# Attention phase of a language-model tower: order of TensorE's work in a superstep, and the PSUM bank of the expert ranks

## The chip, the cores and the metric

The kernel runs on one core of one Trainium2 chip. The metric is the device time of one execution in microseconds (us). All times below are of that one core.

## The reference, cut to what matters

The program is a small tower: token features, then one block of linear attention with a mixture of experts behind it, then a soft mixture of experts. The change touches the first block only. For 8192 tokens of 256 numbers it computes, with `rmsnorm` ahead and 16 heads of 16:

```
q = phi(rope(x Wq + bq));  k = phi(rope(x Wk + bk));  v = x Wv + bv;  g = sigmoid(x Wg + bg)
per chunk of 64 tokens:  S += k^T v;  Z += sum(k);  out = g * (q S) / (q Z + 1e-6)
x = x + out Wo + bo
probs = softmax(rmsnorm(x) router_W + router_b);  the 2 largest of 8 experts per token
rank of a token in its expert = number of earlier tokens that chose it; beyond 1280 it is dropped
```

`phi` is `elu + 1`. Tokens are copied ("dispatched") to the row that expert and rank give, and the expert phase reads them there.

## The kernel before, in words

`attention_phase` handles 64 tiles of 128 tokens in a software pipeline of 80 supersteps. In superstep i each engine runs its own `step(i, u)`, a fixed order written out by hand, on tiles of several ages: a = i is read, a1 = i-1 is normalised, b = i-2 is projected to q, k, v and gate, c = i-3 goes through the state, d = i-4 gets its output product, e = i-5 is prepared for the router. Engines meet through semaphores only, and each runs its list strictly in the order of the text.

TensorE's list in a step (L359 to L447): state product of the first 64 tokens of c (`kv`, L354); the transposes of `xa`, the normalised rows of b, into the bank `p_xt` (L368); the transposes of the attention output of d into `p_tr` (L374) and of the queries of c into `p_num` (L380); the state product of the second 64 tokens; in odd steps the router's logits of two tiles into `p_tok` (L390), which wait for `rread`; the query and key product, one bias matmul and six of 512 columns (`project`, L395 and L132), into `p_qk`; queries times state (L409); the feature product of a into `p_tok` (L418); transposes of `xr` of e into `p_xt` (L424); the value and gate product; the output product (L432); and in nine of the steps the ranks of a batch of tokens (L442, L444), also into `p_tok`. These last wait for `norm1` of this very step, since ScalarE's L526 reads the feature product from the same bank. A batch is 8 tiles (the last two 4). Its routing runs on VectorE over several steps: logits shifted (L775), the first expert chosen, the second chosen (L796 and L780 to L784), picks added up (L804), ranks read and added (L813, L814, which ends with `rread`), rows made.

ScalarE's list (L465 to L531) copies the transposes: `xaT_hi` (L471), `atT_hi` (L475), `qT` (L479); scales `xr` (L484) once GpSimd has its factor; makes `xln` (L495), its sum of squares (L498) and `xa` (L503), each with a factor from GpSimd; copies `xrT` (L507); makes the two halves of `phi` (L513, L516); copies values and gate out of PSUM (L520, L521); normalises the feature product (`n1`, L526); sums the squares of `x1` (L531).

VectorE's list (L656 to L755): masks the state of the first half (`bd`, L666), makes the low parts `xaT_lo` (L676) and `atT_lo` (L680), statistics of the residual (L669, L670), masks the second half, does what routing is due (`route_logits`, L769, in odd steps, waits for the logits), and only behind it the rotary step on the query and key product (L713 to L721), the statistics of the feature product (L728, L734), the attention output (L742), `ph` (L749) and `x1` (L755).

GpSimd's list (L552 to L591): factor of the second norm (L548, L543, L550, behind L670); factor of `xa` (L543, behind L498); from step 19 on two indirect DMAs that dispatch one tile (L572); factor of the first norm (L548, L543, L550, behind L734); gain and shift of `n1` (L584, L585); factor of `xr` (L543); and the residual sum (L591).

Of the kernel before, what the change touches and what calls it, by code (L numbers as in the profile page):

```python
# [15 lines left out]
ALU = mybir.AluOpType  # L16
# [120 lines left out]
def attention_phase(nc, io, feat_dram, xd_dram, yd_dram, res, gates, rows):  # L137
# [4 lines left out]
    with ExitStack() as ctx:  # L142
# [180 lines left out]
        def _(pe):  # L323
# [35 lines left out]
            def step(i, u):  # L359
# [3 lines left out]
                if has(b):  # L363
                    pe.wait_ge(S["xa"], b + 1)
                    wait(pe, S["xaT_lo"], b)
                    wait(pe, S["xrT"], b - 3)
                    for k in range(DH):
                        mm = pe.transpose(p_xt[:, k * P:(k + 1) * P], xa[:, (u - 2) % 2, k * P:(k + 1) * P], ident)  # L368
                    mm.then_inc(S["xaT"], 1)
                if has(d):  # L370
                    pe.wait_ge(S["att"], d + 1)
                    wait(pe, S["atT_lo"], d)
                    for k in range(DH):
                        mm = pe.transpose(p_tr[:, k * P:(k + 1) * P], att[:, u % 2, k * P:(k + 1) * P], ident)  # L374
                    mm.then_inc(S["atT"], 1)
                if has(c):
# [5 lines left out]
                    kv(c, (u - 3) % 4, 1)  # L382
                if pair_at(a) is not None:
                    wait(pe, S["rread"], ranked_until(a - 1))
# [8 lines left out]
                def project(q, bank, done):  # L393
                    c0 = q * 2 * D
                    pe.matmul(bank[:], ones_r[:], bias_hl[:, c0:c0 + 2 * D], start=True, stop=False)  # L395
                    split_product(pe, bank[:], [(xaT_hi[:, k, :], xaT_lo[:, k, :], w_hi[:, k, c0:c0 + 2 * D],
                                                 w_lo[:, k, c0:c0 + 2 * D]) for k in range(DH)],
                                  first=False).then_inc(S[done], 1)
                if has(b):
                    pe.wait_ge(S["xaT_lo"], b + 1)  # L400
                    pe.wait_ge(S["xaT_hi"], b + 1)
                    wait(pe, S["rope_read"], b)
                    project(0, p_qk, "qk")
# [9 lines left out]
                if has(a):  # L413
# [3 lines left out]
                    wait(pe, S["rread"], ranked_until(a - 1))  # L417
# [17 lines left out]
                if batch_at(i, PICKED) is not None:  # L435
# [3 lines left out]
                    wait(pe, S["norm1"], min(a + 1, NT))  # L439
                    wait(pe, S["lcopy"], pairs_until(a))  # L440
                    o, end = D + 2 * N_EXP, D + 2 * N_EXP + (n + 1) * N_EXP
# [155 lines left out]
        def _(dve):  # L597
# [58 lines left out]
            def step(i, u):  # L656
# [15 lines left out]
                if has(c):  # L672
                    masked_state(0)
# [1176 lines left out]
```

## Time and profile before

| what | us |
|---|---|
| median of 3 runs | 2928.43 |
| range of them | 2927.92 to 2931.36 |
| time of the profiled execution | 2932.36 |
| span of its profile | 2930.6 |
| TensorE busy (share of the span) | 2563.0 (87%) |
| GpSimd busy in the span | 1517.8 (52%) |

The profiled execution took 3.93 us more than the median. Its span leaves out 1.76 us around the profiled instructions. In the profile PE is TensorE's matmuls, PEld its weight loads, DVE is VectorE, ACT is ScalarE, POOL is GpSimd. Supersteps of the attention phase lie between about 75 and 820 us of the span. A clock of 1.0 in the rows is 2.4 GHz of TensorE, 0.5 is 1.2 GHz.

### The profile page before, as it was taken

The page shows a single profiled execution, that of the slowest core. Times are in us where ns is not written, and L with a number is a line of the kernel's source. Part 1 is how long each engine was busy: PE and PEld are TensorE (multiplying, and loading weights), DVE is VectorE, ACT ScalarE, POOL GpSimd, SP SyncE. Part 2 cuts the span into 40 slices and gives each one's busy share as a digit, 9 for nine tenths or more (in the row PEclk, how much of TensorE's full clock was granted, in tenths as well). Part 3 has the DMA queues.
Part 4 walks back from the last instruction along what each step waited for, and adds up shares of the span by engine and source line. Part 5 has one row for each costly group of instructions (what it writes and reads, how often), then busy time and mean ns, then how long its engine had stood idle before and what let it go on. Part 6 is the DMA issues. An engine that isn't in the chain of part 4 may idle for free. (4 is left out here: it accounts for less than half of the span.)

```text
span 2930.6 us, 43465 instructions
## 1 busy us (share of the span) xinstructions
PE 2563.0 (87%) x14839; PEld 2024.5 (69%) x14839; DVE 2086.3 (71%) x3542; ACT 1177.1 (40%) x2316; POOL 1517.8 (52%) x1629
## 2 busy tenths in 40 slices
PE   0799888988819999995599999999999589999999
PEld 0566666666619999995365555555555279999999
DVE  6576666666626665563599999999986567777775
ACT  0565555555404333331233333333332145555554
POOL 0555666666551222221567666766754135555556
PEclk9898888888859999997799999999999589999999
DMA  9000000000023222211223232323322854444441
GB/s 245 5 4 13 27 26 19 14 14 13 10 61 94 75 79 86 87 51 53 72 97 105 96 105 101 107 92 104 105 90 80 251 175 138 137 130 140 134 131 58
DMA packets 169005, 250.57 MB, mean 85 GB/s; under 512 B 33812, under 2 KB 83506, under 8 KB 168282
## 3 DMA queue, kind: packets, MB, share of 16 engines
q1 hardware_dynamic: 142904, 201.88, 21.0%
q0 software_dynamic: 15488, 35.49, 4.2%
q10 hardware_dynamic: 10402, 10.49, 1.1%
q8 instruction: 120, 1.97, 0.3%
q14 instruction: 91, 0.75, 0.1%
HBM read 141.04 MB, written 115.34 MB: 87 GB/s over the span
## 5 line engine op out<-in xcount | busy, mean ns | idle before, releaser
L1260 PE MATMUL disp_a<-disp_w,disp_xn 128*128 128x512 f32 x1024 | 461.6, 593 | 3.9 <-DVE slots_acc L1422 2.2
L1729 POOL TENSOR_TENSOR comb_c_lo<-comb_cc,comb_c_hi 128x512 fp32r<-128x512 f32 x256 | 330.2, 1293 | 252.2 <-ACT comb_c_hi L1706 240.0
L1297 ACT ACTIVATE disp_w<-disp_w 128x1024 f32<-128x1024 f32 x128 | 135.6, 1060 | 535.6 <-DVE disp_w L1399 535.6
L1260 PEld LDWEIGHTS disp_a<-disp_w,disp_xn 128*128 128x128 f32 x1024 | 193.4, 189 | 202.4 <-issue 181.7
L1682 PE MATMUL comb_y<-all_hi,comb_c_hi 128*128 128x256 f32 x1024 | 297.9, 291 | 4.2 <-POOL comb_c_lo L1729 4.2
L1682 PE MATMUL comb_y<-all_hi,comb_c_lo 128*128 128x256 f32 x1024 | 290.4, 284 | 0.0
L1682 PE MATMUL comb_y<-all_lo,comb_c_hi 128*128 128x256 f32 x1024 | 290.3, 283 | 0.0
L1327 POOL TENSOR_TENSOR disp_halves<-disp_w 128x512 f32<-128x512 f32 x128 | 165.4, 1292 | 197.4 <-ACT disp_w L1297 196.9
L1718 ACT ACTIVATE comb_e<-comb_l 128x512 f32<-128x512 f32 x256 | 153.0, 598 | 264.6 <-PE comb_l L1666 264.1
L132 PE MATMUL disp_l<-all_hi,disp_xT_hi 128*128 128x512 f32 x512 | 238.3, 465 | 16.1 <-ACT disp_lb L1299 15.9
L1332 POOL TENSOR_TENSOR disp_w<-disp_w,disp_ru 128x1024 f32<-128x1024 f32 x128 | 248.5, 1942 | 5.4 <-DVE disp_ru L1410 5.4
L1757 DVE TENSOR_TENSOR comb_s<-comb_s,comb_e 128x512 f32<-128x512 f32 x224 | 156.2, 697 | 110.4 <-ACT comb_e L1718 107.4
L1682 PEld LDWEIGHTS comb_y<-all_lo,comb_c_hi 128*128 128x128 f32 x1024 | 196.1, 191 | 12.6 <-issue 3.6
L132 PE MATMUL disp_l<-all_hi,disp_xT_lo 128*128 128x512 f32 x512 | 203.4, 397 | 0.0
L132 PE MATMUL disp_l<-all_lo,disp_xT_hi 128*128 128x512 f32 x512 | 203.2, 397 | 0.0
L1682 PEld LDWEIGHTS comb_y<-all_hi,comb_c_hi 128*128 128x128 f32 x1024 | 196.9, 192 | 8.6 <-POOL comb_c_lo L1729 4.7
L1682 PEld LDWEIGHTS comb_y<-all_hi,comb_c_lo 128*128 128x128 f32 x1024 | 196.9, 192 | 0.0
L1394 DVE TENSOR_REDUCE disp_mb<-disp_l 128x32 f32<-128x1024 f32 x128 | 154.2, 1204 | 45.0 <-PE disp_l L132 44.3
L132 PE MATMUL moe_ph<-moe_xT_hi,moe_w_hi 128*128 128x256 f32 x640 | 183.5, 287 | 0.0
L1312 POOL DMA_INDIRECT disp_yb<-scratch_expert_rows,all_rows x128 | 132.2, 1033 | 98.1 <-DVE all_res L1364 39.9
L1014 ACT ACTIVATE moe_hid<-moe_ph,moe_b 128x256 f32<-128x256 f32 x320 | 152.2, 476 | 74.2 <-PE moe_ph L132 72.9
L132 PE MATMUL moe_ph<-moe_xT_lo,moe_w_hi 128*128 128x256 f32 x640 | 180.2, 282 | 0.0
(261 smaller groups left out, 7237.0 us busy)
## 6 DMA issues: line engine op xcount, KB each, us to landing
scratch_logits<-disp_lb SPq DMA_DIRECT2D x128, 512.0 KB, 2.7
comb_lt<-scratch_logits SPq DMA_DIRECT2D x64, 1024.0 KB, 5.1
moe_raw<-L_attn_W SPq DMA_DIRECT2D x16, 1024.0 KB, 6.9
sexp_ew<-L_ffn_expert_w SPq DMA_DIRECT2D x64, 256.0 KB, 3.7
scratch_dispatched<-att_zero ACTq DMA_DIRECT2D x10, 1024.0 KB
moe_xrow<-scratch_dispatched SPq DMA_DIRECT2D x40, 256.0 KB, 4.4
scratch_expert_rows<-moe_y POOLq DMA_DIRECT2D x40, 256.0 KB, 3.0
out<-all_res SPq DMA_DIRECT2D x16, 512.0 KB, 7.0
```

Of the source, the lines that this page charges most:

```text
L132: mm = pe.matmul(out, lhs, rhs, start=first and i == 0, stop=last and i == n - 1)
L1014: act.activation(hid[:, m, :], p_h[m % 4][:, 0:R], ACT.Gelu, bias=b1[:, ep, m:m + 1]).then_inc(S["gelu"], 1)
L1260: mm = pe.matmul(p_a[bank % 3][:], xn[:, g % 2, 2 * m + a, h * (P + 1):h * (P + 1) + P], w[:, k % RING, a * QS:(a + 1) * QS], start=m == 0 ...
L1297: act.activation(w[:, k % RING], w[:, k % RING], ACT.Exp).then_inc(S["e"], 1)
L1312: pool.indirect_dma_start(yb[:, a, c, :], None, yd_dram, bass.IndirectOffsetOnAxis(ap=rows[:, c, 2 * n + a:2 * n + a + 1], axis=0), bounds ...
L1327: pool.tensor_tensor(halves[:, k % 2], v[:, :, 0:SOFT_P // 2], v[:, :, SOFT_P // 2:SOFT_P], ALU.add).then_inc(S["halved"], 1)
L1332: pool.tensor_tensor(v, v, ru[:, k % 2].rearrange("p (n a) -> p n a", a=1).broadcast_to([P, PE_N, SOFT_P]), ALU.mult).then_inc(S["d"], 1)
L1394: st.did(dve.tensor_reduce(mb[:], by_expert(l), X, ALU.max))
L1682: mm = pe.matmul(p_y[bank % 3][:, a * D:(a + 1) * D], lhs[:, k % WEIGHTS, cs], rhs[:, j, :], start=j == 0 and a == 0 and n == 0, stop=j == ...
L1718: act.activation(e[:, k % EXPS, :], p_l[k % 2][:], ACT.Exp).then_inc(S["e"], 1)
L1729: pool.tensor_tensor(c_lo[:, k % WEIGHTS, :], cc[:, k % WEIGHTS, :], c_hi[:, k % WEIGHTS, :].bitcast(F32), ALU.subtract).then_inc(S["clo"], 1)
L1757: ins = dve.tensor_tensor(p_s[c % 3][:], p_s[c % 3][:], e[:, k % EXPS, :], ALU.add)
```

## The change

The transposes of `xa` move from the start of TensorE's step to the end of the step before. The transposes of the attention output now wait for `rread` of ranks made two steps or more ago. The query and key product comes ahead of the logits and is cut behind its first four matmuls, where the second half's state product is put. The logits and the feature product no longer wait for `rread`. The rank products write to columns 256 and up of `p_tr` and wait for `atT_lo` in place of `norm1` and `lcopy`. On ScalarE the copy `xrT` moves from ahead of L513 to behind L516. On VectorE `xaT_lo` and the mask of the first half change places, and the ranks are read from `p_tr`. No instruction is added or taken out.

```diff
--- before.py
+++ after.py
@@ -360,16 +360,10 @@
                 a, b, c, d, e = i, i - 2, i - 3, i - 4, i - 5
                 if has(c):
                     kv(c, (u - 3) % 4, 0)
-                if has(b):
-                    pe.wait_ge(S["xa"], b + 1)
-                    wait(pe, S["xaT_lo"], b)
-                    wait(pe, S["xrT"], b - 3)
-                    for k in range(DH):
-                        mm = pe.transpose(p_xt[:, k * P:(k + 1) * P], xa[:, (u - 2) % 2, k * P:(k + 1) * P], ident)
-                    mm.then_inc(S["xaT"], 1)
                 if has(d):
                     pe.wait_ge(S["att"], d + 1)
                     wait(pe, S["atT_lo"], d)
+                    wait(pe, S["rread"], ranked_until(i - 2))
                     for k in range(DH):
                         mm = pe.transpose(p_tr[:, k * P:(k + 1) * P], att[:, u % 2, k * P:(k + 1) * P], ident)
                     mm.then_inc(S["atT"], 1)
@@ -379,9 +373,27 @@
                     for k in range(DH):
                         mm = pe.transpose(p_num[:, k * P:(k + 1) * P], ph[:, cp, k * P:(k + 1) * P], ident)
                     mm.then_inc(S["tq"], 1)
-                    kv(c, (u - 3) % 4, 1)
+                def project(q, bank, done, between=None):
+                    c0 = q * 2 * D
+                    pe.matmul(bank[:], ones_r[:], bias_hl[:, c0:c0 + 2 * D], start=True, stop=False)
+                    halves = [(xaT_hi[:, k, :], xaT_lo[:, k, :], w_hi[:, k, c0:c0 + 2 * D], w_lo[:, k, c0:c0 + 2 * D]) for k in range(DH)]
+                    split_product(pe, bank[:], halves[0:1], first=False, last=False)
+                    if between is not None:
+                        between()
+                    split_product(pe, bank[:], halves[1:2], first=False).then_inc(S[done], 1)
+
+                def second_half():
+
+                    if has(c):
+                        kv(c, (u - 3) % 4, 1)
+                if has(b):
+                    pe.wait_ge(S["xaT_lo"], b + 1)
+                    pe.wait_ge(S["xaT_hi"], b + 1)
+                    wait(pe, S["rope_read"], b)
+                    project(0, p_qk, "qk", second_half)
+                else:
+                    second_half()
                 if pair_at(a) is not None:
-                    wait(pe, S["rread"], ranked_until(a - 1))
                     pe.wait_ge(S["xrT"], e)
                     wait(pe, S["norm1"], min(a, NT))
                     wait(pe, S["lcopy"], pair_at(a))
@@ -390,17 +402,6 @@
                             mm = pe.matmul(p_tok[:, D + v * N_EXP:D + (v + 1) * N_EXP], xrT[:, v, k, :], w_r[:, k, :],
                                            start=k == 0, stop=k == DH - 1)
                     mm.then_inc(S["logit"], 1)
-                def project(q, bank, done):
-                    c0 = q * 2 * D
-                    pe.matmul(bank[:], ones_r[:], bias_hl[:, c0:c0 + 2 * D], start=True, stop=False)
-                    split_product(pe, bank[:], [(xaT_hi[:, k, :], xaT_lo[:, k, :], w_hi[:, k, c0:c0 + 2 * D],
-                                                 w_lo[:, k, c0:c0 + 2 * D]) for k in range(DH)],
-                                  first=False).then_inc(S[done], 1)
-                if has(b):
-                    pe.wait_ge(S["xaT_lo"], b + 1)
-                    pe.wait_ge(S["xaT_hi"], b + 1)
-                    wait(pe, S["rope_read"], b)
-                    project(0, p_qk, "qk")
                 if has(c):
                     pe.wait_ge(S["qT"], c + 1)
                     pe.wait_ge(S["bd"], 2 * c + 2)
@@ -414,7 +415,6 @@
                     pe.wait_ge(feat_in[u % 2], (a - u % 2) * 8 + 16)
                     wait(pe, S["norm1"], a)
                     wait(pe, S["lcopy"], pairs_until(a))
-                    wait(pe, S["rread"], ranked_until(a - 1))
                     pe.matmul(p_tok[:, 0:D], feat[:, u % 2, :], mtab[:], start=True, stop=True).then_inc(S["tok"], 1)
                 if has(e):
                     pe.wait_ge(S["xr"], e + 1)
@@ -436,14 +436,22 @@
                     bt = batch_at(i, PICKED)
                     n = ROUTED[bt][1]
                     pe.wait_ge(S["picked"], bt + 1)
-                    wait(pe, S["norm1"], min(a + 1, NT))
-                    wait(pe, S["lcopy"], pairs_until(a))
-                    o, end = D + 2 * N_EXP, D + 2 * N_EXP + (n + 1) * N_EXP
-                    pe.matmul(p_tok[:, o:end], tri_b[:], picked[:, 0:n + 1, :].rearrange("p a b -> p (a b)"), start=True, stop=True, skip_group_check=True)
+                    wait(pe, S["atT_lo"], min(max(d + 1, 0), NT))
+                    o, end = D, D + (n + 1) * N_EXP
+                    pe.matmul(p_tr[:, o:end], tri_b[:], picked[:, 0:n + 1, :].rearrange("p a b -> p (a b)"), start=True, stop=True, skip_group_check=True)
                     for v in range(1, n + 1):
-                        mm = pe.matmul(p_tok[:, o + v * N_EXP:end], ones_b[:], picked[:, 0:n + 1 - v, :].rearrange("p a b -> p (a b)"),
+                        mm = pe.matmul(p_tr[:, o + v * N_EXP:end], ones_b[:], picked[:, 0:n + 1 - v, :].rearrange("p a b -> p (a b)"),
                                        start=False, stop=True, skip_group_check=True)
                     mm.then_inc(S["rank_ps"], 1)
+                if has(a - 1):
+
+                    n = a - 1
+                    pe.wait_ge(S["xa"], n + 1)
+                    wait(pe, S["xaT_lo"], n)
+                    wait(pe, S["xrT"], n - 3)
+                    for k in range(DH):
+                        mm = pe.transpose(p_xt[:, k * P:(k + 1) * P], xa[:, n % 2, k * P:(k + 1) * P], ident)
+                    mm.then_inc(S["xaT"], 1)
 
             def before(b):
                 pe.wait_ge(zeroed, b + 1)
@@ -501,10 +509,6 @@
                     act.wait_ge(S["rr1"], a1 + 1)
                     wait(act, S["xaT"], a1 - 1)
                     act.activation(xa[:, pp, :], xln[:, (u - 1) % 4, :], ACT.Copy, scale=rr1[:, pp:pp + 1]).then_inc(S["xa"], 1)
-                if has(e):
-                    act.wait_ge(S["xrT_ps"], e + 1)
-                    wait(act, S["logit"], e // 2)
-                    act.copy(xrT[:, (u - 5) % 2, :, :].rearrange("p k n -> p (k n)"), p_xt[:, 0:D]).then_inc(S["xrT"], 1)
                 if has(b):
                     pp = (u - 2) % 2
 
@@ -514,6 +518,11 @@
                     act.wait_ge(S["mn"], b + 1)
                     wait(act, S["ph"], b)
                     act.activation(ex[:], mn[:], ACT.Exp, scale=-1.0).then_inc(S["ex"], 1)
+                if has(e):
+                    act.wait_ge(S["xrT_ps"], e + 1)
+                    wait(act, S["logit"], e // 2)
+                    act.copy(xrT[:, (u - 5) % 2, :, :].rearrange("p k n -> p (k n)"), p_xt[:, 0:D]).then_inc(S["xrT"], 1)
+                if has(b):
                     act.wait_ge(S["vg"], b + 1)
                     wait(act, S["kv"], 2 * (b - 1))
                     wait(act, S["att"], b - 1)
@@ -669,12 +678,12 @@
                     st.link(dve.bn_stats(stt[:], src))
                     dve.bn_aggr(mv[:, pp, :], stt[:]).then_inc(S[done], 1)
 
-                if has(c):
-                    masked_state(0)
                 if has(b):
                     dve.wait_ge(S["xaT_hi"], b + 1)
                     dve.tensor_tensor(xaT_lo[:].rearrange("p k n -> p (k n)"), p_xt[:, 0:D],
                                       xaT_hi[:].bitcast(F32).rearrange("p k n -> p (k n)"), ALU.subtract).then_inc(S["xaT_lo"], 1)
+                if has(c):
+                    masked_state(0)
                 if has(d):
                     dve.wait_ge(S["atT_hi"], d + 1)
                     dve.tensor_tensor(atT_lo[:].rearrange("p k n -> p (k n)"), p_tr[:, 0:D],
@@ -809,9 +818,9 @@
             def route_ranks(bt):
                 n = ROUTED[bt][1]
                 dve.wait_ge(S["rank_ps"], bt + 1)
-                o = D + 2 * N_EXP
-                st.link(dve.tensor_tensor(rank[:, 0:n], p_tok[:, o:o + n * N_EXP].rearrange("p (a n) -> p a n", n=N_EXP), each_tile(carry[:], n), ALU.add))
-                dve.tensor_tensor(carry[:], p_tok[:, o + n * N_EXP:o + (n + 1) * N_EXP], carry[:], ALU.add).then_inc(S["rread"], 1)
+                o = D
+                st.link(dve.tensor_tensor(rank[:, 0:n], p_tr[:, o:o + n * N_EXP].rearrange("p (a n) -> p a n", n=N_EXP), each_tile(carry[:], n), ALU.add))
+                dve.tensor_tensor(carry[:], p_tr[:, o + n * N_EXP:o + (n + 1) * N_EXP], carry[:], ALU.add).then_inc(S["rread"], 1)
                 st.link(dve.tensor_scalar(place[:, 0:n], rank[:, 0:n], float(CAP), float(DROPPED), ALU.is_ge, ALU.mult))
                 st.link(dve.tensor_tensor(place[:, 0:n], place[:, 0:n], rank[:, 0:n], ALU.add))
                 st.link(dve.tensor_tensor(place[:, 0:n], place[:, 0:n], each_tile(cst[:, C_OFF:C_OFF + N_EXP], n), ALU.add))
```

## Rows read from the trace of the kernel before

**Rows 1.** The page: busy time of each engine over the whole span
```profile
PE 2563.0 (87%) x14839; PEld 2024.5 (69%) x14839; DVE 2086.3 (71%) x3542; ACT 1177.1 (40%) x2316; POOL 1517.8 (52%) x1629
```

**Rows 2.** Windows: start:end, length, busy us of PE, PEld, DVE, ACT, POOL, clock, DMA
```profile
260.00:770.00 510.00, 450.13 (x2319) 338.77 (x2318) 337.83 (x960) 267.87 (x717) 341.98 (x579) 0.85 0.06 18
...
770.00:860.00 90.00, 34.08 (x192) 27.32 (x191) 33.09 (x132) 17.70 (x49) 48.03 (x57) 0.63 0.11 31
...
575.90:589.40 13.50, 13.50 (x46) 9.95 (x46) 7.90 (x23) 5.43 (x14) 7.81 (x15) 0.50 0.03 10
```

**Rows 3.** Waits of POOL, 260 to 770 us: total us, times, longest
```profile
POOL att_n1g L584 <- ACT att_n L526: 40.0, 44, 2.7
...
POOL att_ve L548 <- DVE att_mv L734: 18.1, 9, 3.4
...
POOL att_ve L548 <- DVE att_mv L670: 4.6, 6, 1.5
```

**Rows 4.** Timeline of one loop of POOL: start us, length us, engine, line
```profile
649.78 0.73 POOL L584 TENSOR_TENSOR att_n1g<-att_n,att_gain 128x256 f32<-128x256 f32 x1 [0.68 <-ACT att_n L526]
...
654.51 0.69 DVE L713 TENSOR_TENSOR att_ra<-att_qk,att_rope 128x512 f32<-128x512 f32 x1 [1.60 <-PE att_qk L132]
...
657.03 0.18 DVE L734 BATCH_NORM_AGGREGATE att_mv<-att_st 128x2 f32<-128x6 f32 x1
...
658.29 0.67 POOL L548 TENSOR_SCALAR att_ve<-att_mv 128x1 f32<-128x1 f32 x1
...
660.65 0.73 POOL L584 TENSOR_TENSOR att_n1g<-att_n,att_gain 128x256 f32<-128x256 f32 x1 [0.68 <-ACT att_n L526]
```

**Rows 5.** Timeline of the same loop's end, ACT, DVE and PE
```profile
658.92 0.73 PE L354 MATMUL att_kv<-att_v,att_ph 64*128 64x136 f32 x4 [0.38 <-DVE att_ph L749]
...
660.01 0.56 ACT L526 ACTIVATE att_n<-att_tok,att_nb,att_rs 128x256 f32<-128x256 f32 x1 [1.56 <-POOL att_nb L550]
...
661.26 0.43 DVE L676 TENSOR_TENSOR att_xaT_lo<-att_xt,att_xaT_hi 128x256 fp32r<-128x256 f32 x1 [1.13 <-ACT att_xaT_hi L471]
...
661.74 0.50 PE L395 MATMUL att_qk<-att_bias_hl,att_ones_r 128*128 128x512 f32 x1 [0.63 <-DVE att_xaT_lo L676]
```

**Rows 6.** Timeline of step 9 (154 to 158 us): logits, then query and key
```profile
154.41 1.06 PE L390 MATMUL att_tok<-att_w_r,att_xrT 128*128 128x8 f32 x8
...
155.32 0.48 PE L395 MATMUL att_qk<-att_bias_hl,att_ones_r 128*128 128x512 f32 x1
...
157.24 0.69 DVE L713 TENSOR_TENSOR att_ra<-att_qk,att_rope 128x512 f32<-128x512 f32 x1 [1.56 <-PE att_qk L132]
```

**Rows 7.** Timeline of steps 40 and 41, where ranks are made
```profile
508.55 0.57 ACT L526 ACTIVATE att_n<-att_tok,att_nb,att_rs 128x256 f32<-128x256 f32 x1 [1.36 <-POOL att_nb L550]
...
509.21 0.19 PE L442 MATMUL att_tok<-att_picked,att_tri_b 128*128 128x72 bf16 x1 [3.08 <-issue]
...
513.12 1.88 PE L390 MATMUL att_tok<-att_w_r,att_xrT 128*128 128x8 f32 x8 [0.86 <-DVE att_carry L814]
...
518.11 0.69 DVE L713 TENSOR_TENSOR att_ra<-att_qk,att_rope 128x512 f32<-128x512 f32 x1 [2.80 <-PE att_qk L132]
...
522.63 0.56 ACT L526 ACTIVATE att_n<-att_tok,att_nb,att_rs 128x256 f32<-128x256 f32 x1 [0.58 <-POOL att_nb L550]
```

**Rows 8.** Timeline of step 47, at the lower clock: L769 to L784 choose a second expert
```profile
576.46 0.57 ACT L526 ACTIVATE att_n<-att_tok,att_nb,att_rs 128x256 f32<-128x256 f32 x1 [1.56 <-POOL att_nb L550]
...
577.64 1.27 PE L354 MATMUL att_kv<-att_v,att_ph 64*128 64x136 f32 x4
...
578.84 1.87 PE L390 MATMUL att_tok<-att_w_r,att_xrT 128*128 128x8 f32 x8
...
580.57 0.77 PE L395 MATMUL att_qk<-att_bias_hl,att_ones_r 128*128 128x512 f32 x1
...
582.12 0.23 DVE L784 TENSOR_TENSOR att_pick<-att_eq,att_kx 128x64 f32<-128x64 f32 x1
...
584.01 0.69 DVE L713 TENSOR_TENSOR att_ra<-att_qk,att_rope 128x512 f32<-128x512 f32 x1 [1.67 <-PE att_qk L132]
```

## The prediction

> **What bounds the kernel now.** I read the page first, then windows by stage, then the waits of GpSimd, then the timeline of single supersteps. TensorE is busy for 87% of the span and GpSimd for 52% [rows 1], but the change touches only the attention phase, so the phase decides. In its main stretch, 260 to 770 us, some 45 supersteps take 510 us, 11.3 us each; TensorE seems busy for 450 us at a granted clock of 0.85, GpSimd for 342 us [rows 2]. Neither is full. From step 19 on GpSimd also dispatches a tile per step, and its list then closes a loop with ScalarE: from gain (L584) to gain 10.87 us pass [rows 4], though in that loop TensorE ran partly at the lower clock and VectorE waited 1.60 us for the query and key product. So the loop is GpSimd's: it has its own work, and two answers from ScalarE that it must wait for in every loop, one of them the 0.68 us ahead of L584.
>
> What GpSimd waits beyond that is what the other engines cost [rows 3]: 40.0 us ahead of L584 in 44 loops, of which 44 x 0.68 = 29.9 are the unavoidable answer, so 10.1 are excess; 18.1 behind the statistics of L734; 4.6 behind L670. Together 32.8 us. No reordering of TensorE can win more in this stretch, and each delay that stays inside the loop's slack costs nothing.
>
> The slack can be read too. With L526 at 649.14 (0.64 before L584; the same distance as 660.01 to 660.65) the rotary step L713 began at 654.51, its statistics were ready at 657.03 + 0.18 = 657.21, 2.70 us later, and GpSimd came for them at 658.29 [rows 4, 5]. So L713 may begin up to 658.29 - 2.70 - 649.14 = 6.4 us after the L526 of the step before; later than that, each microsecond lengthens the step.
>
> **The change part by part.**
>
> *Ranks in another bank.* In seven steps (16, 24, ... 64) the rank product waits for L526 of its own step: TensorE idles 3.08 us, and the next step's logits wait 0.86 us more for the ranks to be read [rows 7]. From L526 to L526 that pair takes 522.63 - 508.55 = 14.08 us, 3.2 over the undisturbed loop. Both waits go. What is late next is `xaT_lo`: ScalarE takes the copy L471 only behind L526 and L531, so it was complete 661.26 + 0.43 - 660.01 = 1.68 us after L526 [rows 5], with or without an early transpose. At the higher clock L713 then comes 1.73 + 1.92 (product, [rows 6]) + 0.7 (state product, its length in [rows 5]) + 0.91 (logits, [rows 6]) + 0.2 (copying them, an estimate from VectorE's 0.2 us operations) = 5.46 us after L526, inside 6.4, and all 3.2 us are won. At the lower clock it is 1.73 + 3.44 + 1.20 + 1.73 + 0.2 = 8.30 us [rows 8], 516.85 in place of 518.11, and 1.25 us are won. I take 2.0, as TensorE still idles ahead of the product (below). Seven pairs: -14 us, between -9 and -22.
>
> *Query and key ahead of the logits.* This does not bring the rotary step forward in odd steps. VectorE's `route_logits` waits for the logits and stands ahead of L713, and the diff leaves it there. Before, the logits ran ahead of the product and were read while it ran; now VectorE has to let them pass behind it. Seven steps (15, 23, ... 63) also choose the second expert between logits and L713: the logits ended at 580.71, the choice at 582.12 + 0.23 = 582.35, hidden before since L713 came at 584.01 [rows 8]. Now 1.64 - 0.2 = 1.45 us stand in the open. At the higher clock 5.46 + 1.45 - 6.4 = 0.5 us are paid, at the lower 1.45 + 8.30 - 7.55 = 2.2. I take 1.4: +10 us, between +4 and +15.
>
> *State products between the halves.* Before, the second state product, the transposes of `xa` and the logits filled the time in which `xaT_lo` was awaited. Now TensorE has one state product and four transposes there. It began at 658.92 and the product could start at 661.74 [rows 5]; with 0.7 + about 0.5 us of work in these 2.8, some 1.6 us are idle in place of 0.63, and the state product lies behind it in the open. In the other eleven odd steps (21 to 61, without those of the ranks and of the choice) L713 moves from 7.55 to 8.30 us at the lower clock, 1.9 beyond the slack, and stays within it (5.46) at the higher. What changes is how often the lower clock falls there. I take 1.1 us: +12, between 0 and 11 x 1.9 = 21.
>
> *Even steps, and steps before 19.* L713 comes 1.73 + 1.92 + 0.7 = 4.35 us after L526 at the higher clock, 6.4 at the lower: just covered. I put 0.1 us on 22 even steps and 0.2 on the first steps, where no dispatch gives slack: +3, between -3 and +10.
>
> *Costed at nothing.* The early transposes of `xa`: ScalarE's list, held by L526, covers them. The copy `xrT` behind L516 lets L513 start 0.35 us earlier, but GpSimd's loop covers that; without the cover it would be a gain. The exchange of `xaT_lo` and the first mask on VectorE costs nothing while the statistics L670 still land ahead of GpSimd's residual sum. No DMA moves, and no queue of SP. Behind 770 us GpSimd only dispatches (48 us busy in 90, [rows 2]), so what is won or lost earlier is carried to the end.
>
> Sum: -14 + 10 + 12 + 3 = +11 us. The profiled execution took 2932.36 us, so it would become 2943; it stood 3.93 above the median of 2928.43, so the median would become **2939**.
>
> **The clock.** In step 47 the clock was 0.5 from 575.9 to 589.4, products and all, and L713 came 7.55 us after L526, beyond the 6.4 [rows 2, 8]. The change puts a wait of about 1.6 us close behind the one for `ph` (0.38 us in [rows 5]) and cuts the product in two, so I expect low stretches at more of the odd steps, not fewer. The Trainium skill, page "TensorE: Matmul & The Clock Gate", section "Part 4: PE-mode transpose", adds that transposes do not count as work for the clock. By that rule the transposes moved into the idle stretch would not hold it up; no row here shows transposes alone.
>
> **Rivals.**
> Faster, by one mechanism: the waits of the rank steps go and TensorE, no longer stopped for 3 us, keeps the higher clock through the product. Then the pairs give 7 x 3.2 = 22 us, the choice costs 4, the rest 1: -17, or **2911**. For it: the longest steps of the trace are these pairs. Against: the new wait for `xaT_lo`. It decides wherever L713 stays within 6.4 us of L526. Chance 0.33.
> No difference: gain and costs cancel within 6 us, as GpSimd's loop is a floor under most steps; **2928**. Chance 0.17.
> Slower as forecast, **2939**: 0.38, its own range 2934 to 2950.
> The clock goes down in every odd step. Then the pairs give 7 x 1.25 = 9, the choice costs 15, the eleven steps 21, even and early steps 10: +37, **2965**. For it: 1.6 us of idle in each odd step. Against: the other low stretches may end sooner than step 47's. Chance 0.12. The same page, section "What's actually happening", says that throttled is the default and activity releases it, which speaks for this case; the trace agrees so far as TensorE was busy for all 13.50 us of step 47's low stretch before the clock came back [rows 2].
>
> **How the numbers follow.** About 0.2%, 6 us, is what a measurement can tell from no change. Slower: 0.38 + 0.12 = 0.50; same 0.17; faster 0.33. The range takes in most of both sides, from 2906 (the faster case with its first pair, which has no dispatch to hide behind, giving more) to 2960.
>
> **What would show it.** L442 directly behind the output product, no wait of 3 us. L769 behind the product and L713 0.1 to 0.2 us behind it in odd steps, behind L784 in seven of them. TensorE idle some 1.6 us ahead of L395, released by L676. GpSimd's waits behind L734 more often than 9 times. The mean clock in 260 to 770 us at or below 0.85. It is wrong if that clock rises, if L713 in odd steps comes at most 6.4 us behind L526 throughout, or if `xaT_lo` comes earlier against L526.

## The result, and the profile after

The median of five runs is 2948.93 us (2944.38 to 2959.04), against 2931.36 us (2927.92 to 2934.59) for the kernel before on the same chip: a ratio of 1.0065, with a 95% interval of 1.0042 to 1.0088. The change makes the kernel slower, by 12 to 26 us. The profiled execution took 2944.75 us (span 2943.1) against 2932.36, so the rows below show 12.4 of these microseconds. One execution of e12 below, the profiled one, ran at a granted clock of 0.65 and took 3722.97 us; that run's median and ratio leave it out.

First the main stretch of [rows 2], then two stretches of 10 us inside it (start:end, length, busy us of PE, PEld, DVE, ACT, POOL, clock):

```profile
260.00:770.00 510.00, 467.94 (x2242) 336.58 (x2240) 318.38 (x920) 261.05 (x692) 341.80 (x559) 0.80 0.05 18
...
458.65:468.75 10.10, 10.10 (x31) 6.56 (x31) 5.60 (x15) 3.65 (x8) 6.86 (x12) 0.50 0.07 22
...
482.60:492.60 10.00, 10.00 (x32) 6.60 (x31) 6.87 (x22) 3.99 (x10) 6.28 (x11) 0.50 0.06 22
```

TensorE seems busier than before (467.94 against 450.13 us) although it passes fewer matmuls (2242 against 2319): the clock is 0.80 where it was 0.85. GpSimd is as busy as before (341.80, 341.98). In 458.65:468.75 and again in 482.60:492.60, TensorE is never idle and all of it runs at half the clock. Between L535 (the old L526) of step 19 and that of step 63 the lower clock holds for 201.4 us, before for 146.8; the whole stretch from step 19 to step 63 took 501.6 us before and takes 521.6 now.

The waits of GpSimd and of TensorE in 260:770 (what waited, for what, total us, times, longest), to be read beside [rows 3]:

```profile
POOL att_n1g L593 <- ACT att_n L535: 52.8, 43, 2.3
...
POOL att_ve L557 <- DVE att_mv L743: 12.9, 18, 2.1
...
PE att_qk L378 <- DVE att_xaT_lo L683: 25.8, 35, 2.0
...
PE att_xt L453 <- ACT att_xrT L524: 10.1, 11, 1.4
```

GpSimd does not wait longer for the statistics, which the rotary step feeds (12.9 against 18.1 us), but for ScalarE's L535 (52.8 against 40.0). TensorE waits 35 times ahead of the query and key product, 25.8 us in all. One even step and the start of the next, from the timeline (start us, length us, engine, line; in brackets the idle time and what ended it):

```profile
456.67 0.56 ACT L535 ACTIVATE att_n<-att_tok,att_nb,att_rs 128x256 f32<-128x256 f32 x1 [0.97 <-POOL att_nb L559]
...
457.92 0.42 DVE L683 TENSOR_TENSOR att_xaT_lo<-att_xt,att_xaT_hi 128x256 fp32r<-128x256 f32 x1 [1.75 <-ACT att_xaT_hi L479]
...
458.40 0.61 PE L378 MATMUL att_qk<-att_bias_hl,att_ones_r 128*128 128x512 f32 x1 [1.20 <-DVE att_xaT_lo L683]
...
460.23 1.27 PE L354 MATMUL att_kv<-att_v,att_ph 64*128 64x136 f32 x4
...
463.11 0.69 DVE L722 TENSOR_TENSOR att_ra<-att_qk,att_rope 128x512 f32<-128x512 f32 x1 [1.13 <-PE att_qk L132]
...
466.19 0.23 POOL L557 TENSOR_SCALAR att_ve<-att_mv 128x1 f32<-128x1 f32 x1 [0.17 <-DVE att_mv L743]
...
468.98 0.37 ACT L529 COPY att_v<-att_vg 128x256 f32<-128x256 f32 x1 [2.21 <-PE att_vg L132]
...
469.52 0.57 ACT L535 ACTIVATE att_n<-att_tok,att_nb,att_rs 128x256 f32<-128x256 f32 x1
...
470.17 0.73 POOL L593 TENSOR_TENSOR att_n1g<-att_n,att_gain 128x256 f32<-128x256 f32 x1 [2.29 <-ACT att_n L535]
...
471.58 0.50 PE L378 MATMUL att_qk<-att_bias_hl,att_ones_r 128*128 128x512 f32 x1 [0.31 <-DVE att_xaT_lo L683]
```

Read from L535 at 456.67: `xaT_lo` is complete 1.67 us later, the product starts at 458.40 behind 1.20 us of idleness, and the clock falls with it (its length is 0.61 in place of 0.50, the next state product takes 1.27 in place of 0.73). The rotary step L722 comes at 6.44, at the edge of the slack of 6.4; its statistics cost GpSimd 0.17 us at 466.19. But the value and gate product is not done before 468.98, 12.31 us after L535, and L529, which copies its result, stands ahead of the next L535 on ScalarE. So the step takes 12.85 us, and GpSimd waits 2.29 us ahead of L593. The odd step that follows waits 0.31 us ahead of its product and runs at the higher clock.

In other even steps the idle time lies elsewhere. Step 40, from the same timeline:

```profile
504.23 0.41 PE L453 MATMUL att_xt<-att_cst,att_xa 128*128 128x128 f32 x2 [1.40 <-ACT att_xrT L524]
...
506.69 0.80 PE L378 MATMUL att_qk<-att_bias_hl,att_ones_r 128*128 128x512 f32 x1 [0.53 <-DVE att_xaT_lo L683]
```

Here 1.40 us are spent ahead of the early transposes and 0.53 ahead of the product, and the clock falls too (at 506.4).

The rank step, to be read beside [rows 7]:

```profile
517.72 0.57 ACT L535 ACTIVATE att_n<-att_tok,att_nb,att_rs 128x256 f32<-128x256 f32 x1
...
517.80 0.21 PE L441 MATMUL att_tr<-att_picked,att_tri_b 128*128 128x72 bf16 x1
...
523.50 0.68 DVE L722 TENSOR_TENSOR att_ra<-att_qk,att_rope 128x512 f32<-128x512 f32 x1
...
528.69 0.56 ACT L535 ACTIVATE att_n<-att_tok,att_nb,att_rs 128x256 f32<-128x256 f32 x1 [0.97 <-POOL att_nb L559]
```

The rank products follow at once, and from L535 to L535 10.97 us pass in place of 14.08.

Sorting the steps 20 to 63 by kind gives the account. A step is counted from the L526 (now L535) of the step before to its own; the columns "before" and "after" are mean us of one step, the last two us of all steps of the kind:

| steps | count | before | after | all of them | forecast |
|---|---|---|---|---|---|
| even | 22 | 10.73 | 12.29 | +34 | +2 |
| behind a rank step | 5 | 14.53 | 10.98 | -18 | -10 |
| choice of a second expert | 6 | 12.13 | 11.78 | -2 | +8 |
| other odd steps | 11 | 10.91 | 11.42 | +6 | +12 |

Together +20 us. The steps ahead of them gave back 2.8: up to step 16 the changed kernel lost 6.5 us, in steps 17 to 19 it won 9.3, most of it behind the first ranks (14.89 before, 10.01 after) and in step 19. The expert phase gave some 5 more back in this execution (its first product came 18.2 us later, its end 13.0).

### The profile page after: what moved, and what is told of

The parts are those of the page before. It is cut to its first block and busy times, and to the rows that moved or that the text cites. A ratio compares the mean times of both kernels' runs of the same rounds, so it can differ in the third digit from the quotient of the medians.

```text
span 2943.1 us, 43391 instructions
## 1 busy us (share of the span) xinstructions
PE 2592.7 (88%) x14839; PEld 2024.2 (69%) x14839; DVE 2079.5 (71%) x3542; ACT 1177.4 (40%) x2316; POOL 1534.4 (52%) x1629
## 5 line engine op out<-in xcount | busy, mean ns | idle before, releaser
L1691 PEld LDWEIGHTS comb_y<-all_lo,comb_c_hi 128*128 128x128 f32 x1024 | 195.9, 191 | 12.6 <-issue 3.6
```

Source lines behind the costliest of these rows:

```text
L1691: mm = pe.matmul(p_y[bank % 3][:, a * D:(a + 1) * D], lhs[:, k % WEIGHTS, cs], rhs[:, j, :], start=j == 0 and a == 0 and n == 0, stop=j == ...
```

## The experiments

Two theories stood against each other. **C**: the wait for `xaT_lo` close ahead of the product lets the clock fall, and the lower clock makes the steps long. **R**: the ring through the rotary step is to blame, since the logits and the second state product now lie between the query and key product and the rotary step, and VectorE lets them pass first. Each label gives one kernel. The kernels e4, e7, e10 and e11 have four bias matmuls more per step, whose result the real product overwrites. Medians stand beside the kernel before in the same comparison (2930.55, 2930.96 or 2932.70 us).

**e1_ranks_only.** The kernel before, with the ranks in `p_tr` and what belongs to it: the transposes of the attention output wait for `rread`, the logits and the feature product no longer do (the diff is cut to the rank products).

```diff
-                    wait(pe, S["norm1"], min(a + 1, NT))
-                    wait(pe, S["lcopy"], pairs_until(a))
-                    pe.matmul(p_tok[:, o:end], tri_b[:], ...
+                    wait(pe, S["atT_lo"], min(max(d + 1, 0), NT))
+                    pe.matmul(p_tr[:, o:end], tri_b[:], ...
```

> The kernel before with one part of the change alone: the rank products go to the transposes' bank and no longer wait for the norm of the same step. Theory C (the change loses by its wait ahead of the query and key product, which sends TensorE's clock down for 10.2 us in every pair of steps) and theory R (it loses because logits and state product now lie between that product and the rotary step) both keep the forecast's gain of this part: seven pairs of steps lose 2 us or more each, so 2911 to 2917 us beside 2931, ratio 0.993 to 0.996. If instead the bank is worth nothing, it stays within 0.2% of 2931 and the pair of steps 40 and 41 still takes about 14 us from L526 to L526.

2901.07 us, ratio 0.9899 (0.9871 to 0.9928). Its windows and its waits:

```profile
260.00:770.00 510.00, 451.89 (x2440) 341.62 (x2439) 353.65 (x1006) 277.85 (x747) 354.76 (x598) 0.89 0.06 19
```

```profile
POOL att_n1g L582 <- ACT att_n L524: 31.3, 45, 1.0
...
POOL att_ve L546 <- DVE att_mv L732: 7.0, 5, 2.2
```

-29 us, twice the forecast's 14 and below the expected range. Most of it lies in the steps of the stops themselves: between steps 19 and 63 this kernel wins 24 us, of which 19 in the five steps behind the ranks (10.75 in place of 14.53) and 5 in the six choice steps (11.26 in place of 12.13). The clock rose too (0.89), and the lower clock held for 99.0 us in that stretch in place of 146.8; the stop and the lower clock behind it are not told apart. So the ranks' bank is the good part of the change, and the rest of it, put on top, costs some 48 us.

**e2_uncut_product.** The changed kernel, with the second state product ahead of an uncut product.

```diff
+                second_half()
                 if has(b):
                     pe.wait_ge(S["xaT_lo"], b + 1)
...
-                    project(0, p_qk, "qk", second_half)
+                    project(0, p_qk, "qk")
```

> The changed kernel with the query and key product uncut: the second state product runs ahead of it again. C: the wait for the low part shrinks from 1.2 us by the 0.66 us of the state product, so the clock falls less often and even steps of 12.8 us become about 11; total about 2925 to 2935. R: only the state product leaves the path, 0.66 us at the higher and 1.2 at the lower clock, while the clock falls as often as before; even steps 12.8 stay near 12.3 and the total is 2938 to 2945.

2947.56 us, 1.0054 (1.0031 to 1.0076), the clock 0.85. The even steps fell to 10.91 us, as C has it, but the odd ones rose to 12.87 (11.42 in the changed kernel). TensorE's longest wait in 260:770 shows what stands in the way:

```profile
PE att_kv L354 <- DVE att_bd L674: 56.7, 43, 2.3
```

The second state product needs the first half's mask, and the change has put that behind `xaT_lo` on VectorE. The edit made a wait of its own, up to 2.3 us, so it decides nothing between C and R. It does show what the cut is for: with the masks in their new place, this product can't come earlier.

**e4_filled_wait.** The changed kernel with work in the wait.

```diff
                 if has(b):
+                    wait(pe, S["rope_read"], b)
+                    for _ in range(4):
+                        pe.matmul(p_qk[:], ones_r[:], bias_hl[:, 0:2 * D], start=True, stop=True)
                     pe.wait_ge(S["xaT_lo"], b + 1)
```

> The changed kernel with four more bias products of 512 columns ahead of the query and key product, written to its own bank and overwritten: 0.93 us of extra work at the higher clock, put into the wait of 1.2 us, no result changed. C: with the wait filled the clock stays up, even steps go from 12.8 to about 11 us, total 2905 to 2925 although TensorE does more. R: the extra work can only cost: the total is the changed kernel's 2949 or up to 10 us above.

2901.24 us, 0.9902 (0.9880 to 0.9924). Windows, waits, and the place in the timeline:

```profile
260.00:770.00 510.00, 464.18 (x2619) 343.35 (x2620) 343.88 (x1004) 276.86 (x747) 353.55 (x593) 0.97 0.06 19
...
451.00:464.00 13.00, 11.65 (x69) 8.85 (x70) 7.21 (x22) 7.35 (x21) 9.09 (x17) 1.00 0.07 23
```

```profile
POOL att_n1g L595 <- ACT att_n L537: 30.7, 45, 0.7
...
PE att_qk L378 <- DVE att_xaT_lo L685: 12.1, 20, 0.8
```

```profile
451.91 1.17 PE L392 MATMUL att_qk<-att_bias_hl,att_ones_r 128*128 128x512 f32 x4
...
453.87 0.50 PE L378 MATMUL att_qk<-att_bias_hl,att_ones_r 128*128 128x512 f32 x1 [0.78 <-DVE att_xaT_lo L685]
```

More work on TensorE, and 48 us less than the changed kernel, more than even C expected (2905 to 2925). The fill (L392) takes 1.17 us and leaves 0.78 us idle, and with that the clock stays at 1.00 through the step shown and at 0.97 over the stretch; the even steps take 10.75 us in place of 12.29. All else is the changed kernel's: logits behind the product, route ahead of the rotary step. R can't give this; C does.

**e6_logits_first.** The changed kernel, with the logits back ahead of the product.

```diff
+                if pair_at(a) is not None:
+                    pe.wait_ge(S["xrT"], e)
...
                 if has(b):
                     pe.wait_ge(S["xaT_lo"], b + 1)
```

> The changed kernel with the logits back ahead of the query and key product in odd steps, their waits as changed. The forecast (and R) put 10 us on the choice of the second expert and 12 us on the other odd steps for this order: 2927 to 2935. C: odd steps run at the higher clock and inside GpSimd's loop, so only the choice steps win 1 us each, and the even steps stay at 12.8: 2938 to 2946, unless the odd steps' wait, now filled by the logits, changes where the clock falls.

2924.25 us over ten runs, 0.9988 (0.9970 to 1.0007), the clock 0.83, the lower clock 174.1 us between steps 19 and 63. About half of the 48 us come back. The logits (1.06 us in [rows 6]) fill the wait in odd steps, and the route is hidden again, so both theories may have a share in it; it lies below what either forecast, and can't part them.

**e5_high_part_early.** The changed kernel; ScalarE's copy `xaT_hi` moves to the end of its step, ahead of L535, so that the wait for `xaT_lo` goes.

```diff
+                if has(a1):
+                    act.wait_ge(S["xaT"], a1 + 1)
+                    wait(act, S["vg"], a1)
+                    act.copy(xaT_hi[:].rearrange("p k n -> p (k n)"), p_xt[:, 0:D]).then_inc(S["xaT_hi"], 1)
                 if has(a):
                     pp = u % 2
                     act.wait_ge(S["rstd1"], a + 1)
```

> The changed kernel with ScalarE's copy of the high part (L479) taken at the end of its step, ahead of the norm L535, not at the start of the next: the early transposes are then followed by an early high and low part. C: the wait of 1.2 us ahead of the query and key product goes, so the clock stays up and even steps go from 12.8 to about 11 us without any extra work on TensorE: 2900 to 2915. R: the product starts some 0.5 to 1 us earlier against L535 and the clock falls as before: 2930 to 2940.

2910.23 us (2892.43 to 2914.40), 0.9905 (0.9870 to 0.9939), as C has it. Windows, waits and timeline:

```profile
260.00:770.00 510.00, 440.97 (x2357) 328.69 (x2357) 344.50 (x972) 273.35 (x733) 350.04 (x588) 0.89 0.06 19
```

```profile
PE att_xt L453 <- ACT att_xrT L519: 48.7, 37, 1.9
```
```profile
457.79 0.42 DVE L682 TENSOR_TENSOR att_xaT_lo<-att_xt,att_xaT_hi 128x256 fp32r<-128x256 f32 x1 [0.20 <-ACT att_xaT_hi L529]
...
458.50 0.48 PE L378 MATMUL att_qk<-att_bias_hl,att_ones_r 128*128 128x512 f32 x1
...
458.71 0.56 ACT L534 ACTIVATE att_n<-att_tok,att_nb,att_rs 128x256 f32<-128x256 f32 x1 [0.95 <-POOL att_nb L558]
```

The product now starts ahead of L534 and waits for nothing; the clock is 0.89 and the lower clock holds for 109.2 us. TensorE's idle time has moved ahead of the early transposes (48.7 us), where it costs less: the even steps take 10.85 us, though some odd ones still hold low stretches and take 13 to 14.3. So the wait ahead of the product is shown as the cause of the long even steps from two sides: filled it costs nothing, and without it most of the loss is gone.

**e3_logits_behind_rotary.** The changed kernel; VectorE's `route_logits` and `route_shift` move behind L722.

```diff
-                if pair_at(i) is not None:
-                    route_logits(pair_at(i))
...
                     dve.tensor_tensor(rp[:], ra[:], rb_[:], ALU.add).then_inc(S["rp"], 1)
+                if pair_at(i) is not None:
+                    route_logits(pair_at(i))
```

> The changed kernel with VectorE's reading of the logits (and the shift behind it) moved behind the rotary step, so that the rotary step no longer waits for them. R: odd steps' rotary step comes 1 us earlier, choice steps' 2.5 us: about 2930. C: only the choice steps, which are beyond the loop at 11.9 us, come down by 1 us, seven of them, and the low stretch stays in the even steps: 2938 to 2946. Logits ahead of the product gave 2924, more than C said, so a value below 2935 would mean that the odd steps' order matters through the clock.

2963.99 us, 1.0103 (1.0085 to 1.0122), longer than either theory has it. TensorE's wait in 260:770:

```profile
PE att_tok L418 <- DVE att_lg L779: 11.6, 7, 1.9
```

The feature product goes to the bank of the logits and must wait until VectorE has read them, up to 1.9 us in seven steps. The odd steps are the long ones here (13.3 us, the even ones 11.04), and the lower clock holds for 198.3 us (201.4 in the changed kernel). How much of the loss is this wait and how much is where the clock falls, the run does not tell; the edit as a whole costs 11 to 15 us more than the open route ahead of the rotary step.

**e7_ranks_filled.** e1 with four bias matmuls at the end of each step, ahead of the first state product's wait for `ph`.

```diff
                     mm.then_inc(S["rank_ps"], 1)
+                if has(b):
+                    wait(pe, S["rope_read"], b + 1)
+                    for _ in range(4):
+                        pe.matmul(p_qk[:], ones_r[:], bias_hl[:, 0:2 * D], start=True, stop=True)
```

> The kernel of e1 (ranks alone) with four bias products put at the end of each step, into the wait for the first state product's input (44.6 us in all between 260 and 770 us). C: the granted clock rises from 0.89 towards 0.97, and of the 20 us that GpSimd still waits beyond its loop some 10 to 15 go: 2886 to 2896. If the extra 0.93 us per step come late where TensorE is behind, nothing is won: 2901.

2889.07 us, 0.9857 (0.9837 to 0.9876), as C has it: the best version here. Its windows:

```profile
260.00:770.00 510.00, 465.79 (x2637) 349.08 (x2637) 356.61 (x1030) 275.98 (x753) 355.75 (x598) 0.95 0.06 19
```

The lower clock holds for 44.4 us between steps 19 and 63, in place of 99.0 in e1.

**e11_before_filled.** The same four matmuls in the kernel before, with the ranks left in `p_tok`.

```diff
                     mm.then_inc(S["rank_ps"], 1)
+                if has(b):
+                    wait(pe, S["rope_read"], b + 1)
...
```

> The kernel before with four bias products at the end of each step, nothing else changed. C: the clock rises in the stretch from 0.85 to 0.92 or more and 8 to 15 us go, as from the ranks alone (2901) to ranks with filling (2889): 2916 to 2923; the stalls of the rank steps remain, since 3 us are more than the filling covers. If filling helps only together with the ranks, 2931.

2933.61 us, 1.0002 (0.9989 to 1.0016). Windows and TensorE's wait:

```profile
260.00:770.00 510.00, 459.50 (x2487) 342.53 (x2486) 334.61 (x951) 264.44 (x713) 340.33 (x573) 0.91 0.06 18
```

```profile
PE att_tok L442 <- issue: 17.1, 5, 3.4
```

The clock rose to 0.91 and nothing was won, where C had 2916 to 2923. The choice steps fell to 10.78 us (12.13 before), but the stops of 3.4 us remain, some 10 us of lower clock lie behind each, and the steps behind the ranks take 16 to 17.4 us (14.53 before). In this kernel filling the short waits pays only once the long ones are gone.

**e12_without_ranks.** The changed kernel, with the ranks back in `p_tok` and their old waits.

```diff
-                    wait(pe, S["atT_lo"], min(max(d + 1, 0), NT))
+                    wait(pe, S["norm1"], min(a + 1, NT))
+                    wait(pe, S["lcopy"], pairs_until(a))
```

> The changed kernel without its one useful part: the ranks go back to the feature product's bank with the wait for the norm of the same step and the waits of logits and feature product behind it. If the parts add up, the reorder alone costs the 48 us that lie between the changed kernel (2949) and the ranks alone (2901), and this kernel is at 2949 + 29 = 2978 (2968 to 2988). If the stall of the ranks and the low clock of the reorder fall on the same steps (theory C: a step that is slow anyway hides part of the stall), it is 2955 to 2968.

2956.31 us over four executions (2949.68 to 2958.59), 1.0083 (1.0058 to 1.0108). Inside the change the ranks' bank is worth some 5 to 7 us (0.0018 of the ratio, or 2956.31 - 2948.93), and the two intervals overlap. Alone it is worth 29. In the same way the rest of the change costs 24 us by itself (2956.31 against 2932.70), and 48 on top of the ranks' bank: the parts do not add up. That fits losses that share their lower clock: where it falls in every other step anyway, a stop of 3 us has little left to spoil. The run gives the size alone, not this reason.

**e8, e9 and e10: together.** e8 is e5 with e3's edit, e9 is e5 with e6's, e10 is e9 with four bias matmuls ahead of the early transposes.

> Both edits together, the high part early and the logits read behind the rotary step. C: clock up as in the first, and the choice steps no longer beyond GpSimd's loop, so nearly every step is at the loop's 10.5 to 10.9 us: 2888 to 2900, at or below the kernel with the ranks alone (2901). R: 2915 to 2925.

> The changed kernel with the high part early on ScalarE and the logits ahead of the query and key product. Logits first gave 2924 and the high part early 2910, each against 2949. C: they act on the same thing, the clock and the time from L535 to the rotary step; with both no wait stands ahead of the product and the choice is hidden again, so 2890 to 2902. If the logits ahead of the product only replace the wait that is gone, 2905 to 2912.

> The kernel beside it with four bias products ahead of the early transposes, where TensorE then waits for the copy of the router's rows (48.7 us in all in the kernel with the high part early). C: clock near 1.0 and every step at GpSimd's loop: 2878 to 2890, at or below the 2889 of ranks with filling. If GpSimd's loop is the floor for both, it equals 2889 within 0.2%.

All three missed what was expected: e8 2945.01 us (1.0049, 1.0031 to 1.0067), e9 2952.29 (1.0061, 1.0039 to 1.0084), e10 2926.13 (0.9988, 0.9973 to 1.0004). e8 has e3's wait again, larger:

```profile
PE att_tok L418 <- DVE att_lg L778: 39.4, 21, 3.0
```

e9, two edits that each won, lies above both. From its timeline (the end of step 34 and the start of step 35) and windows:

```profile
450.08 0.41 PE L453 MATMUL att_xt<-att_cst,att_xa 128*128 128x128 f32 x2 [1.25 <-ACT att_xrT L519]
...
453.64 0.77 PE L378 MATMUL att_qk<-att_bias_hl,att_ones_r 128*128 128x512 f32 x1
...
458.51 0.69 DVE L721 TENSOR_TENSOR att_ra<-att_qk,att_rope 128x512 f32<-128x512 f32 x1 [0.68 <-PE att_qk L132]
```

```profile
260.00:770.00 510.00, 461.05 (x2227) 331.64 (x2226) 325.95 (x916) 259.58 (x692) 330.63 (x556) 0.81 0.05 18
...
453.50:463.50 10.00, 10.00 (x31) 6.67 (x31) 5.76 (x18) 3.64 (x8) 7.41 (x12) 0.51 0.06 21
```

TensorE is ahead of ScalarE now and waits 1.25 us for `xrT`, ahead of the early transposes, at the end of the even steps; soon behind it the clock is down (0.51 in the second window), through the query and key product of the odd step (0.77 for its bias matmul). Most odd steps take 13.4 to 15.0 us, the even ones 10.5 to 11.2. Why this wait brings the clock down here, when e5 had 48.7 us of the same waits at a clock of 0.89, no run settles. The fill of e10 raised the clock to 0.89, and steps of 14.4 us remained.

## Why the prediction was right or wrong

The direction held, and 2948.93 lies in the range and in the likeliest case's own (2934 to 2950). The size was given as +11 us; it was +12.4 in the profiled execution and +17.6 in the medians. That this is near is partly luck, as the table shows: its terms miss on both sides.

*Held.* `xaT_lo` complete 1.68 us after L526: so it is in nearly every even step, and at 2.0 in most odd ones. L713 of an odd step at the higher clock at 5.46 us: L722 comes at 5.41 to 5.50 in steps 7, 9, 11 and 17. Choice steps: L722 at 6.9 to 7.5 us, against 5.46 + 1.45 = 6.91. The logits behind the product and the mean clock at or below 0.85 came as told. TensorE is idle ahead of L395 (now L378), but not by the 1.6 us told for odd steps: 0.53 to 1.20 us in even ones, 0.31 in most odd ones. The rival "faster" falls by what was said against it: the wait for `xaT_lo` did bring the clock down.

*Missed: where the clock falls.* "What changes is how often the lower clock falls there", the prediction says of the odd steps, and costs them at +12. It falls in the even ones. At 458.40 the even step waits 1.20 us for `xaT_lo`, at 471.58 the odd step 0.31: behind a step at the lower clock TensorE comes late to its own wait, so the odd step is spared, and the pair repeats. From step 22 to 57, 16 of 18 even steps hold a stretch of 10.2 us of lower clock; not one odd step does. In seven of the 16 the wait is the 1.20 us shown, in the other nine it is 0.53, as in step 40, with 0.6 to 1.6 us more of idle time shortly before it. So "0.1 us on 22 even steps" is what failed: they cost 1.56 each, +34 in place of +2. The odd steps as forecast came only twice, at 59 and 61: there TensorE waits 1.64 us, close to the forecast's 1.6, the clock falls, and they take 14.54 and 13.53 us, which is all of the +6 in the last row of the table.

*Missed: which wait counts.* The prediction looked at the rotary step's slack alone and called 6.4 us "just covered". It was (0.17 us of wait). What was late was the value and gate product: behind the delayed product and at the lower clock it lets L529 start only 12.3 us after L535, and L529 and L530 hold the next L535 on ScalarE. A second deadline stood on the same list and was not costed. "GpSimd's waits behind L734 more often than 9 times" came true (18 times), but in total they fell to 12.9 us.

*Mis-sized: the ranks.* -14 was forecast for seven pairs; -18 came over five of them and -5 at the first (step 17). As the odd steps ran at the higher clock, all of the stop was won, as the prediction's rule said for that clock, and the stop is dearer than the one pair of [rows 7]: the five take 14.53 us on average, not 14.08. Alone, the part gives 29 us (e1).

*Mis-sized: the first steps.* Of the +3 for even and first steps less than 1 us was theirs (3 - 22 x 0.1); up to step 16 they cost 6.5 us.

*The rules weighed.* TensorE was busy for all 10.10 us of a stretch at 0.50 before the clock came back. The Trainium skill ("TensorE: Matmul & The Clock Gate", section "What's actually happening") has throttled as the default and activity as what releases it; the trace agrees. The rival that it spoke for, +37 us with the lower clock in every odd step, did not come. What the Trainium skill says of transposes on that page (section "Part 4: PE-mode transpose") is neither borne out nor refuted: ahead of the wait stand a state product and transposes in the changed kernel and in e4 alike, so no run has transposes alone.

*Open.* Not settled is where in the pair of steps the clock falls, and so why e9 and e8 lie above e5. The same wait does not always bring it down: step 58 waits 1.20 us and stays at the higher clock. Nor are the even steps the long ones everywhere: in e2, e3, e8 and e9 it is the odd ones (12.6 to 13.3 us on average, the even ones 10.6 to 11.0). Theory C names the cause of this kernel's loss, shown by e4 and e5; as a forecast it missed e2, e3, e6, e8, e9, e10 and e11. Nor is it settled how much of e1's 29 us is clock and how much is the stop itself.

## What to carry to other kernels

Before a product is moved up to a point where its operand is just about to land, look at what TensorE does in the last microsecond ahead of it: the waits of 0.5 to 1.2 us cost little themselves, the products at half the clock behind them cost 34 us in the even steps, and four throw-away matmuls took them back. Look at every deadline on the list, not at the tightest one seen before. And try the parts of a change alone and on top of each other: here one of them won 29 us alone and 5 to 7 within the change, and the rest lost 24 alone and 48 on top of it.

## What was not expected of the hardware

Behind a wait of 1.2 us, or waits of 0.37, 0.22 and 0.53 us shortly after one another (steps 22, 38, 46 and 54), with TensorE 92% busy in the stretch as a whole (467.94 of 510 us), the clock went to half, for nearly always the same 10.2 us, again and again 23.9 us apart (434.7, 458.6, 482.5, 506.4), the length of two steps. Total idleness of TensorE does not tell how much lower clock there will be: between 260 and 770 us it fell from 59.9 (510 - 450.13) to 42.1 us (510 - 467.94) with the change, and the lower clock between steps 19 and 63 rose from 146.8 to 201.4 us. And two changes that each raise the clock can give nearly all of it back together (0.80 in the changed kernel, 0.89 in e5 and 0.83 in e6; with both edits, in e9, 0.81).
